# Metaformer of two layers on one core: the sum over the sixteen scan states of mixers two to four moves from a strided VectorE reduction to a VectorE half-sum and TensorE identity matmuls

## What was changed

In mixers 1 to 3, the two strided reductions of a chunk go. In their place VectorE adds states 8 to 15 to states 0 to 7 in one elementwise addition (`fold`), and TensorE sums the eight partial states into PSUM by eight accumulating matmuls with the identity. The skip term is then added to the sum in PSUM (bank 5 for chunks 0 and 1, bank 4 for chunk 2). The first gate moves to the second part of the last fold, and the last gate from step 35 to step 37. The semaphores' counts follow. Mixer 0 stays as it is.

```diff
--- before.py
+++ after.py
@@ -435,6 +435,14 @@
         def bank_of(c, g):
 
             return 0 if c + g == 0 else 6
+
+        def weighted_before(c, j):
+
+            return 2 * j if c == 0 else 2 * JC + (3 * (c - 1) + j) * 3
+
+        def sums_before(c):
+
+            return 0 if c == 0 else 2 * JC + (c - 1) * JC
 
         def states(c, j):
 
@@ -837,11 +845,19 @@
                         for part in range(2):
                             yield step(20 + 5 * j + part)
                             multiply_constants(2 if j + part else 22)
-                            pe.wait_ge(weighted, c * 2 * JC + 2 * j + part + 1)
+                            pe.wait_ge(weighted, 2 * j + part + 1)
                             for n in range(part * NS // 2, (part + 1) * NS // 2):
                                 last = pe.matmul(PS[:, 5, j * TT:(j + 1) * TT], ident, a1[:, j % 2, n, :],
                                                  start=n == 0, stop=n == NS - 1)
                             last.then_inc(yr_ready, 1)
+                else:
+                    for j in range(JC):
+                        yield step((24, 30, 35)[j])
+                        pe.wait_ge(weighted, weighted_before(c, j) + 3)
+                        for n in range(NS // 2):
+                            last = pe.matmul(PS[:, 5 - j // 2, j * TT:(j + 1) * TT], ident, a1[:, j % 2, n, :],
+                                             start=n == 0, stop=n == NS // 2 - 1)
+                        last.then_inc(yr_ready, 1)
                 for j in range(JC):
                     yield step(36 + j)
                     if c == 0:
@@ -1191,7 +1207,7 @@
                             act.wait_ge(sp_ready, c + 1)
                             act.wait_ge(a1_zero, c + 1)
                         if j == 2 and c and part == 0:
-                            act.wait_ge(yr_ready, c * 2 * JC + 2 * (j - 1))
+                            act.wait_ge(yr_ready, sums_before(c) + 1)
                         for n in range(part * NS // 2, (part + 1) * NS // 2):
                             last = act.activation(states(c, j)[:, n, :].rearrange("p (b t) -> p b t", t=L)[:, :, 1:],
                                                   delta[:, j, :].rearrange("p (b t) -> p b t", t=L)[:, :, 1:],
@@ -1558,7 +1574,7 @@
 
                 def scan(j, part):
                     if j == 2 and c and part == 0:
-                        v.wait_ge(yr_ready, c * 2 * JC + 2 * (j - 1))
+                        v.wait_ge(yr_ready, sums_before(c) + 1)
                         link(v.memset(forget(j), 0.0))
                     s, at = states(c, j)[:, halves[part], :], c * 2 * JC + 2 * j + part + 1
                     v.wait_ge(a1_ready, at)
@@ -1573,35 +1589,45 @@
                         .then_inc(weighted, 1)
 
                 def total(j, part):
-                    v.wait_ge(weighted, c * 2 * JC + 2 * j + 2)
+                    v.wait_ge(weighted, 2 * j + 2)
                     v.tensor_reduce(yy[:, j, tokens[part]], states(c, j)[:, :, tokens[part]].rearrange("p n t -> p t n"),
                                     AX.X, ALU.add).then_inc(yr_ready, 1)
 
+                def fold(j, part):
+                    if part == 0:
+                        v.wait_ge(weighted, weighted_before(c, j) + 2)
+                        s = states(c, j)
+                        v.tensor_tensor(s[:, halves[0], :], s[:, halves[0], :], s[:, halves[1], :], ALU.add)\
+                            .then_inc(weighted, 1)
+                    elif j == JC - 1:
+                        v.wait_ge(z_ready, c + 1)
+                        gate(slice(0, JC - 1))
+
                 quad = lambda ap: ap.rearrange("p j (g t) -> p j g t", g=2)
 
                 def gate(js):
-                    v.wait_ge(yr_ready, c * 2 * JC + 2 * js.stop)
+                    v.wait_ge(yr_ready, sums_before(c) + (js.stop if c else 2 * js.stop))
                     for j in range(js.start, js.stop):
                         link(v.scalar_tensor_tensor(yy[:, j, :], uu[:, j, :], vinn[:, j, 5:6],
-                                                    yy[:, j, :] if c or j == JC - 1 else PS[:, 5, j * TT:(j + 1) * TT],
+                                                    yy[:, j, :] if c == 0 and j == JC - 1 else PS[:, 5 - j // 2, j * TT:(j + 1) * TT],
                                                     ALU.mult, ALU.add))
                     v.tensor_tensor(yz[:, js, :, 0:QT], quad(yy[:, js, :]), quad(sz[:, js, :]), ALU.mult)\
                         .then_inc(y_ready, 1)
 
                 order = [(inputs, 0), (scan, 0), (inputs, 1), (weigh, 0), (scan, 1), (inputs, 2), (weigh, 1), (scan, 2),
                          (weigh, 2), (total, 2)] if c == 0 else [
-                    (scan, 0), (weigh, 0), (scan, 1), (total, 0), (weigh, 1), (scan, 2), (total, 1), (weigh, 2), (total, 2)]
+                    (scan, 0), (weigh, 0), (scan, 1), (fold, 0), (weigh, 1), (scan, 2), (fold, 1), (weigh, 2), (fold, 2)]
                 for i, (stage, j) in enumerate(order):
                     for part in range(2):
                         yield step(17 + (2 * i + part) * 18 // (2 * len(order)))
                         if i + part == 0:
                             link(v.memset(yz[:, :, :, :], 0.0))
                             v.wait_ge(bc_in, 16 * (c + 1))
-                        if i == len(order) - 1 and part == 0:
+                        if c == 0 and i == len(order) - 1 and part == 0:
                             v.wait_ge(z_ready, c + 1)
                             gate(slice(0, JC - 1))
                         stage(j, part)
-                yield step(35)
+                yield step(37 if c else 35)
                 gate(slice(JC - 1, JC))
                 yield step(38)
                 for q in range(QN):
```

## The program it belongs to

```python
B_, C_IN, H_, W_ = (16, 512, 24, 12)
HID = 192; INNER = 2 * HID; N_STATE = 16; DT_RANK = 48
...
delta = jax.nn.softplus(dlt @ dt_W + dt_b)
def step(state, inp):
    u_l, d_l, B_l, C_l = inp
    k1 = A[None] * state + B_l[:, None, :] * u_l[:, :, None]
    state = state + d_l[:, :, None] * k1
    y_l = jnp.einsum('bdn,bn->bd', state, C_l)
    return (state, y_l)
...
y = ys.transpose(1, 0, 2) + u * D_param
y = y * jax.nn.silu(z)
out_tok = y @ out_W
...
x = x + _L0_conv_ref(_ln_c(x), ...)
t = _to_tokens(x)
t = t + _L0_ffn_ref(_ln_t(t), L0_ffn_gate_up_proj, L0_ffn_down_proj)
x = _from_tokens(t, x)
x = x + _L1_conv_ref(_ln_c(x), ...)
t = _to_tokens(x)
t = t + _L1_ffn_ref(_ln_t(t), L1_ffn_router_gate, L1_ffn_expert_gate_up, L1_ffn_expert_down)
```

## The kernel as it stood

| | before |
|---|---|
| median of 3 executions | 1163.64 us (1163.23 to 1169.63) |
| the profiled execution's own time | 1161.11 us |
| its span in the profile | 1159.3 us |
| granted TensorE clock, mean | 0.951 |
| TensorE matmuls busy | 1027.6 us (89%) |
| TensorE weight loads busy | 878.4 us (76%) |
| VectorE busy | 738.3 us (64%) |
| ScalarE busy | 474.8 us (41%) |
| GpSimd busy | 281.3 us (24%) |

### Its profile

How to read it: one execution, slowest core, us unless ns; L and a number is a source line. 1 busy time by engine, 2 the same in 40 slices (tenths; PEclk the granted TensorE clock), 3 DMA queues, 4 the chain that set the end, 5 groups by cost and what they waited for, 6 DMA issues and landing times. The chain is left out here.

```text
span 1159.3 us, 18585 instructions
## 1 busy us (share of the span) xinstructions
PE 1027.6 (89%) x6150; PEld 878.4 (76%) x6150; DVE 738.3 (64%) x1446; ACT 474.8 (41%) x991; POOL 281.3 (24%) x264
## 2 busy tenths in 40 slices
PE   6887798789889997889979998899969999999986
PEld 4665698678788897789977786668857878888864
DVE  5787669998667658878775433855557344444327
ACT  3462336423234255126404337424642344443333
POOL 1106303000101002002022333622333434334421
PEclk9998899899899998999989999999989999999995
DMA  8518558776796474455753556543762699986568
GB/s 281 193 43 324 187 178 278 225 269 215 247 341 254 153 263 175 174 193 191 282 204 148 177 210 231 196 171 109 250 239 75 219 343 358 359 329 209 183 250 301
DMA packets 94664, 261.63 MB, mean 226 GB/s; under 512 B 10040, under 2 KB 48408, under 8 KB 78704
## 3 DMA queue, kind: packets, MB, share of 16 engines
q1 hardware_dynamic: 59800, 173.78, 41.5%
q0 software_dynamic: 14624, 48.64, 11.8%
q10 hardware_dynamic: 20152, 38.02, 10.1%
HBM read 168.59 MB, written 91.82 MB: 225 GB/s over the span
## 5 line engine op out<-in xcount | busy, mean ns | idle before, releaser
L730 PE MATMUL ps<-sb_xnH,sb_ring 128*128 128x288 f32 x512 | 161.4, 315 | 18.5 <-DVE sb_sg L1852 6.9
L1052 PE MATMUL ps<-sb_w,sb_xtH 128*128 x344 | 153.4, 446 | 15.7 <-DVE sb_hh L1912 14.3
L731 PE MATMUL ps<-sb_xnH,sb_ring 128*128 128x288 f32 x512 | 155.7, 304 | 0.0
L732 PE MATMUL ps<-sb_xnL,sb_ring 128*128 128x288 f32 x512 | 155.5, 304 | 0.0
L1905 DVE TENSOR_TENSOR sb_xtL<-ps,sb_xtH 128x512 fp32r<-128x512 f32 x86 | 59.3, 690 | 142.0 <-ACT sb_xtH L1333 141.9
L693 POOL DMA_INDIRECT y_dram<-sb_ysb,sb_target x86 | 87.1, 1013 | 240.2 <-ACT sb_ysb L1353 223.0
L1054 PE MATMUL ps<-sb_w,sb_xtH 128*128 x344 | 138.8, 404 | 0.0
L1053 PE MATMUL ps<-sb_w,sb_xtL 128*128 x344 | 137.9, 401 | 0.0
L730 PEld LDWEIGHTS ps<-sb_xnH,sb_ring 128*128 128x128 f32 x512 | 101.0, 197 | 23.8 <-issue 8.7
L684 POOL DMA_INDIRECT sb_xs<-xn_dram,sb_source x86 | 88.6, 1030 | 67.9 <-DVE sb_source L1808 42.1
L731 PEld LDWEIGHTS ps<-sb_xnH,sb_ring 128*128 128x128 f32 x512 | 100.9, 197 | 0.5 <-issue 0.5
(11 more groups left out here) (256 smaller groups left out, 2270.8 us busy)
## 6 DMA issues: line engine op xcount, KB each, us to landing
w_dram<-sb_ring SPq DMA_DIRECT2D x48, 1024.0 KB, 5.2
sb_w<-w_dram SPq DMA_DIRECT2D x48, 1024.0 KB, 7.3
sb_ring<-w_dram SPq DMA_DIRECT2D x24, 1024.0 KB, 6.7
sb_raw<-in_w_ffn SPq DMA_DIRECT2D x24, 512.0 KB, 6.2
sb_raw<-in_w_ffn SPq DMA_DIRECT2D x48, 256.0 KB, 5.3
sb_X<-in_x SPq DMA_DIRECT2D x16, 576.0 KB, 8.7
sb_g<-y_dram ACTq DMA_DIRECT2D x18, 512.0 KB, 7.5
xn_dram<-sb_XN ACTq DMA_DIRECT2D x14, 512.0 KB, 6.4
```

The source lines that it names most:

```text
L730: pe.matmul(out_ap, w[0], xh, start=start, stop=False)
L731: pe.matmul(out_ap, w[1], xh, start=False, stop=False)
L732: return pe.matmul(out_ap, w[0], xl, start=False, stop=stop)
L1052: pe.matmul(PS[:, 1, :], xtH[:, i % 2, k, :], wh, start=k == 0, stop=False)
```

## Timing with the edit

Change in run time: +2.9%.

| | before | after |
|---|---|---|
| median | 1166.0 us (4 runs, 1163.23 to 1169.63) | 1198.18 us (4 runs, 1194.54 to 1205.41) |
| ratio | 1 | 1.0291, 95% interval 1.0257 to 1.0325 |
| span of the profiled execution | 1159.3 us | 1203.6 us |
| granted TensorE clock, mean | 0.951 | 0.936 |
| VectorE busy | 738.3 us | 729.0 us |

The change costs 32 us, although VectorE does less. The two profiled executions lie further apart than the medians: 44.3 us in span, as the one after is the slowest of its four (1205.41 us) and the one before a quick one (1161.11 us). So differences read from these two traces are up to some 12 us too large in total; about 5 us of that is mixer 0, unchanged code, which is taken up at the end.

A forecast was written before the change was run, and what follows sets the result against it. No engine alone was taken as the bound: VectorE tighter in mixer 1, TensorE in mixer 3 and half of mixer 2. Terms of -2, 0, 0 and +1 gave -1 us, leaned to -2: 1161.6 us, range 1153 to 1171.

The forecast's parts named there:

- The handovers: Mixers 1 to 3: fold to TensorE and TensorE's sum to the last gate cost perhaps 0.3 us each mixer, +1 us.
- its rival: Nine TensorE waits of about 0.8 us, 8.6 us of matmuls, only 6 us back: 1173 us; no separate chance.
- time to give back: Mixer 1: TensorE's 5.2 us idle read as VectorE's backlog; 4 of 5.0 us return, 2 us charged: -2 us.
- The matmuls' own time: Mixers 1 to 3: 72 identity matmuls at 0.12 us each add 8.6 us to TensorE, 2.9 in each mixer.
- VectorE's relief: Mixers 1 to 3: 22.7 us of reductions go, 7.7 us of additions come; VectorE relieved of 15.0 us, 5.0 each.

## Afterwards

### Why the prediction was wrong

The forecast was 1161.6 us, no real change; the kernel took 1198.18 us, 2.9% more. The main cause, which the runs show: TensorE's new wait for VectorE's fold comes one step after the fold for the first two chunks of each mixer, in a list that TensorE follows in order, while TensorE runs ahead of VectorE there. So it stands 25.6 us at six of nine waits, the clock behind them is 1.2 GHz, and the sums and the feed-forward work behind them run late, so that VectorE in turn waits for TensorE (51.5 us in all, 5 of them in mixer 0, against 28.0 before). With these sums two steps later, that of the third chunk one step later (and ScalarE's decays of the third chunk one step later, because they overwrite states), the time was 1164.6 us, a ratio of 1.0015 (0.9977 to 1.0053), with all folds and matmuls in place. The decays' later step alone left 1190.73 us.

- **The handovers were the step that failed.** The prediction put TensorE's wait for the fold and the gates' wait for the sum at 0.3 us in each mixer, 1 us in all. TensorE's idle time at the folds alone was 25.6 us: 10.5 us in mixer 1, 11.0 in mixer 2, 4.2 in mixer 3. The prediction named this as its rival, with 0.8 us for each of nine waits and 1173 us at the end: right mechanism, but 2.8 us on average, up to 7.0. The rows before gave a warning: VectorE was busy 10.17 and 11.88 of 12 us in mixer 1, so a wait for its newest result ends only when its backlog does. The prediction read this as time to give back and did not ask what stood in the queue in front of the fold. Idle time at the folds is not the loss itself, though: TensorE's waits for VectorE, all together, rose by 13.2 us only (99.2 to 112.4), since part of the new ones takes the place of old ones. The Trainium skill, page "Trainium Architecture — The Big Picture", section "What this means for kernel authors", puts it so that one engine's work does not block another's unless a semaphore is put between them; here one was, nine times, and the trace agrees.
- **The clock had no term at all.** Behind each idle stretch of 3.46 us or more the eight matmuls of a sum took 3.69 us, behind shorter ones 1.90 to 2.00 us. The low clock was there before (behind a stop of 4.73 us in mixer 1), but the change made more of it: in three stretches of 60 to 70 us over mixers 1 to 3 the granted clock went from 0.91, 0.92 and 1.00 to 0.86, 0.82 and 0.92. As an estimate, if there are only the two levels, the mean granted clocks (0.951 over 1159.3 us, 0.936 over 1203.6 us) make 114 us at the low one before and 154 us after, with idle time counted in and with some 10 us of the difference in mixer 0. The sums cost 26.2 us in place of the 17.8 us that they cost when they were placed later. The Trainium skill, page "TensorE: Matmul & The Clock Gate", section "Why this matters for your kernels", tells of a loop in which TensorE waits for a DMA ahead of every matmul, goes idle and runs the matmul at the low clock. Here it waited for VectorE, and the trace agrees.
- **The matmuls' own time was taken at half.** Sixteen rows in 1.90 us were read as sixteen matmuls, 0.12 us each and 8.6 us in all. They are eight: the page of the profile counts 6150 TensorE matmul rows before and 6294 after, 144 more for 72 matmuls. At the full clock the change adds 9 x 1.90 = 17.1 us. By itself this did not decide the outcome: with as many identity matmuls added to the kernel before, and no wait, it took 1175.82 us, a ratio of 1.0079, 9 us and not 17.1; that part of them filled idle time is likely, but not shown.
- **Waits and matmuls hurt most as a pair.** The waits without matmuls measured 1.0108, the matmuls without waits 1.0079, together 1.0187 if they only add up; both in one kernel, with nothing waiting for the sums, measured 1.029 (1.0225 to 1.0354). VectorE's waits for TensorE show it as well: 30.5 us with the waits alone, 30.7 us with the matmuls alone, 40.6 us with both. The changed kernel's trace shows how: after 7.01 us of waiting TensorE does 3.69 us of sums before the feed-forward matmuls that VectorE needs, and VectorE then stands idle for 4.32 us. With waits alone its longest idle stretch in that mixer was 2.24 us. The size of this extra part, about 1%, is uncertain: taken together, the three intervals leave it open by about 0.8% either way.
- **VectorE's relief was overestimated, and did not pay.** Forecast were 15.0 us less; its busy time fell by 9.3 us, from 738.3 to 729.0. The 18 reductions had taken 22.7 us, the nine folds take 11.8 us in place of the 7.7 us priced, as three of them ran beside GpSimd (see the last section). That part of the relief comes back as time, 2 us in mixer 1, was argued and not seen: with the fold and VectorE's own reduction of the eight states (23.3 us together, no relief) the kernel measured 1.0021, and with all the relief and the sums placed later 1.0015. In no run did relief of VectorE show as a gain.
- **The gates' later steps** are not the cause: the kernel with the gates at those steps, but neither a sum nor a wait for the fold on TensorE, measured 1.0021 (0.9988 to 1.0053).

What stays open: how the 32 us divide between waiting, the low clock and the delay passed on to VectorE, as no run changed the clock alone. Between the changed kernel and the one with later sums the spans of the profiled executions differ by 40.0 us, where the medians differ by 33.6. Idle time at the folds is 21.0 us less there, and the sums are 8.4 us shorter, and about 5 us arose in unchanged code (below); these figures overlap with other waits and need not add up.

### What to carry to other kernels

When work is handed from a backlogged engine to one that runs ahead and follows a fixed order, place the consumer late enough for the backlog to drain: moving the sums by one or two steps, and ScalarE's decays by one, made 1198 us into 1164.6 us here with the same instructions. Price such a wait by what stands in the producer's list ahead of the result in that stretch, not by the operation's own length. Add a term for TensorE's clock wherever it may stand about as long as the stretches of 3.46 to 7.01 us here, each of which was followed by the low clock. Before pricing a matmul from timeline rows, check how many rows one of them leaves.

### What the runs showed of the hardware

**A fold of two SBUF tiles gets slower beside GpSimd's multiplication; a reduction of one tile did not.** VectorE's and GpSimd's timelines of the changed kernel in mixer 3:

```profile
761.75 3.55 DVE L1600 TENSOR_TENSOR sb_a<-sb_a 128x576 f32<-128x576 f32 x1
```

```profile
761.92 2.76 POOL L645 TENSOR_TENSOR sb_db<-sb_dx,sb_Bb 128x576 f32<-128x576 f32 x2
```

The fold takes 3.55 us where the undisturbed ones take 0.75, longer by 2.80 us, about the 2.76 us of GpSimd's two multiplications beside it. The folds of the first chunk in mixers 1 and 2 took 1.84 and 1.95 us beside one multiplication each. In the kernel before, the four reductions that ran beside the same multiplications took 1.29 to 1.33 us, within the 1.16 to 1.35 us of all eighteen. The Trainium skill, page "SBUF — State Buffer", section "SBUF: two separate sides", has VectorE's operations with two SBUF inputs and GpSimd's take turns on a shared port pair; the trace agrees. TensorE's waits of 7.01, 3.98 and 3.54 us ended with just these folds, so the 1.09, 1.20 and 2.80 us by which they were longer are part of those waits. The wait in mixer 3 would have been under 1 us without it, as an estimate by subtraction.

**The clock can also fall where no long stop stands in front, in one execution and not in the next.** Mixer 0 is the same code in all kernels. In the changed kernel's profiled execution TensorE idled for 1.29 us ahead of its first sum there; that sum took 2.00 us and the next three 3.52 us each. Before, it idled for 1.03 us, and the three took 1.90 to 2.00 us. In the kernel with later sums the stop was 1.39 us and the clock stayed high, so the length of this stop does not explain the fall, and its cause stays open. The low clock made VectorE wait 5.03 us, and the first fold of mixer 1 came at 205.94 us, where it came at 201.32 us with later sums; 4.6 us is of the order of the scatter between executions of one kernel.
